# A Sqrt on ScalarE in the layer norm's head, bias products moved, and the last update piece in two halves

## The chip, the cores and the metric

One Trainium2 chip, all 8 cores, each with 4 of the 32 graphs. The metric is the device time in microseconds of the slowest core. The kernel before took 53.29 us, the median of three runs (53.02 to 53.31).

## The reference

For x (32 graphs, 256 nodes, 128 channels) and a 0/1 adjacency:

```python
h = jnp.maximum(_layernorm(x, axis=-1), 0.0)
x = x + gnn(h, adj)
# gnn, with xc = h transposed:
c = relu(bn1(conv1(xc)))                      # 1x1 convolution
x_conv = relu(bn2(conv2(c)) + xc)             # 17 taps
s = h @ w_se.T + b_se                         # 3 features
A = exp(-dist(s, s)) * mask
x_nmp = A @ relu(h @ w_msg.T + b_msg)
gi = [x_conv, x_nmp] @ w_ih.T + b_ih;  gh = h @ w_hh.T + b_hh
r = sigmoid(gi_r + gh_r);  z = sigmoid(gi_z + gh_z)
out = (1 - z) * tanh(gi_n + r * gh_n) + z * h
```

`_layernorm` is (x - mean) / sqrt(var + 1e-5).

## The kernel before, in words

Each core holds 1024 tokens (TOK) as eight tiles of 128 (TILES), in two halves of four. Nothing loops over blocks of work: the program is one straight line for each engine, its order written out by hand, with semaphores between the engines. 

**Transfers.** SyncE issues x groups 0 and 2 (two tiles each), `first_sb` (conv1 and message weights, vectors), the 17 taps `w2_raw`, the gate weights; then it waits for the taps and issues mask and residual, and at the end the four pieces of the output (L185 to L198). ScalarE issues x groups 1 and 3 and, once VectorE has zeroed `brow`, the bias row (L229 to L233).

**Head.** VectorE takes statistics (L355) and moments (L361) of four tiles, adds eps (`var_eps`, L365) and negates the mean (L366). GpSimd raises `var_eps` to -0.5 (L216). The tiles are then normalised: 0, 1, 4, 5, 6 by VectorE in one operation (L369), 2, 3, 7 by ScalarE in two, `centre` (L236) and `scaled` (L240). TensorE runs warm-up matmuls on `ones` (L602): 13, then 1 after the statistics, 1 after `var_eps`, 2 after `rstd`, each in two passes, so two records. It then transposes (L611) four tiles into a bank, which ScalarE evacuates with Relu to `h` (L244). The message bias is put into the message banks by two matmuls (L619) whose operand `brow_parts` VectorE splits into a rounded row and a low row (L442 to L447); they stand after the first transposes. Then come conv1 (L616) of half 0, the second transposes, message matmuls (L626), conv1 of half 1, the space features (L635), the rest of the messages. `conv1_evac` (L248) gives `c1`.

**Middle.** The 17 taps are worked in a form with fewer products: VectorE sums taps (`w2_sum`, L385) and takes differences of `c1` (`dif0` L474, `dif_ab`, `pair_ab` and so on). The first set runs in plain float32 (L597), the others as three products of a rounded high part and a low part (L592; high parts by ScalarE, low parts by VectorE, L382). VectorE's order is L465 to L516. Between them stand the hidden part of the candidate gate (L638), the distances (L653) whose Exp is ScalarE's (L253), and the aggregation of messages (L597, `aggregate`). `base_sum`, `own_sum` and `pair_sum` (L518 to L536) put conv2 together.

**Gates.** L749 to L765: reset gate in two halves, candidate in two, update gate in four pieces of 256 columns (PIECES, order 2, 3, 0, 1), each from a hidden, a content and an aggregate part. Then for each piece: `update_tanh` (ScalarE, L284), `kept` (L412) and `update` (L418) on VectorE, store (L196).

Of the kernel before, what the change touches and what calls it, by code (L numbers as in the profile page):

```python
# [4 lines left out]
P = 128  # L5
# [4 lines left out]
TILES = TOK // P  # L10
# [22 lines left out]
WARM_UP, WARM_STATS, WARM_VAR, WARM_RSTD = 13, 1, 1, 2  # L33
# [3 lines left out]
PIECES = [slice(k * QB, (k + 1) * QB) for k in (2, 3, 0, 1)]  # L37

# [10 lines left out]
def gnn_layer(nc, x_tok, x_chan, mask_t, first, bias_rows, w2, wg, out):  # L49
# [3 lines left out]
    with ctx:  # L53
# [3 lines left out]
        def sem(name):  # L57
# [6 lines left out]
        brow, brow_hi, brow_low_row = sb("brow", [P, P]), sb("brow_hi", [P, P], f32r), sb("brow_low_row", [P, P])  # L64
        brow_parts, ones_r = sb("brow_parts", [P, P], f32r), sb("ones_r", [P, P], f32r)
# [7 lines left out]
        minus_half = sb("minus_half", [P, TILES])  # L73
# [6 lines left out]
        var_eps, rstd = sb("var_eps", [P, TILES, 1]), sb("rstd", [P, TILES, 1])  # L80
# [28 lines left out]
        s_x, s_out = [sem(f"s_x{g}") for g in range(GROUPS)], [sem(f"s_out{q}") for q in range(len(PIECES))]  # L109
# [3 lines left out]
        pool_chain, ident_set, half_set, ones_set, ones_r_set, pad_set = (  # L113
            sem(n) for n in ("pool_chain", "ident_set", "half_set", "ones_set", "ones_r_set", "pad_set"))
# [3 lines left out]
        st_done, mom_done, var_done, mean_done, rstd_done, xn_done, ctr_done, xa_done = (  # L118
            sem(n) for n in ("st_done", "mom_done", "var_done", "mean_done", "rstd_done", "xn_done", "ctr_done", "xa_done"))
# [21 lines left out]
        rh_done, brow_zero, brow_hi_done, brow_low_done, bias_set, e_done, nk_done, y_done = (  # L141
            sem(n) for n in ("rh_done", "brow_zero", "brow_hi_done", "brow_low_done", "bias_set", "e_done", "nk_done",
# [41 lines left out]
        def _(sp):  # L184
# [9 lines left out]
            for q, at in enumerate(PIECES):  # L194
                sp.wait_ge(y_done, q + 1)
                sp.dma_start(out[:, at], final[:, at]).then_inc(s_out[q], 16)  # L196
            for q in range(len(PIECES)):
                sp.wait_ge(s_out[q], 16)  # L198

        @block.gpsimd  # L200
        def _(pool):
# [16 lines left out]
            pool.tensor_tensor(scale_c[:], tmp_c[:], minus_half[:, 0:2], ALU.pow).then_inc(scale_pow, 1)  # L218
# [9 lines left out]
        def _(act):  # L228
            for g in (1, 3):  # L229
                at = slice(g * GROUP, (g + 1) * GROUP)  # L230
                act.dma_start(xt[:, at], x_tok[g]).then_inc(s_x[g], 16)
            act.wait_ge(brow_zero, 1)
            act.dma_start(brow[0:2], bias_rows).then_inc(s_row, 16)  # L233
# [103 lines left out]
            for b in range(CORE_B):  # L337
                affinity(b)
# [8 lines left out]
            for q in range(len(PIECES)):  # L347
                update_tanh(q)
# [466 lines left out]
```

## Time and profile before

| what | us |
|---|---|
| median of three runs | 53.29 (53.02 to 53.31) |
| the profiled execution, its own time | 52.83 |
| its span, core by core, 0 to 7 | 50.5, 50.5, 50.6, 50.8, 50.9, 50.8, 50.5, 50.7 |
| TensorE matmuls busy | 45.2 (89% of the span) |
| VectorE busy | 40.7 (80%) |
| ScalarE busy | 25.2 (50%) |
| GpSimd busy | 4.7 (9%) |

The profile is of one execution; a span runs from a core's first to its last instruction. In rows, the first number is the start in us from the span's start, the second the time in us until the last instruction of the group ends; then engine (PE is TensorE, DVE VectorE, ACT ScalarE, POOL GpSimd, SPq and ACTq the issue of transfers), line, operation, written tile, arrow, read tiles, shapes, count, and in brackets the engine's idle time before it and what ended that. The profile's slices give the granted clock of TensorE as full in every slice.

### The profile page before, as it was taken

To read this page: it belongs to the slowest core of one execution; us is meant where nothing else is said; L and a number is where in the kernel's file an instruction comes from. 1 tells how busy PE (TensorE), PEld (TensorE's weight loads), DVE (VectorE), ACT (ScalarE), POOL (GpSimd) and SP (SyncE) were. 2 spreads that over 40 slices of the span, in tenths; PEclk is the share of its full clock that TensorE was granted. 3 is DMA by queue.
4 is the path that set the end of the run, shared out by engine and by line. 5 is a ranking of instruction groups with operands and counts; after the bars stand their busy time and mean duration, and the time that the engine had idled before them with its cause. 6 is when DMAs were issued, how large, how long until landed. Compare 5 with 4: busy or idle time off the path is not lost.

```text
span 50.7 us, 802 instructions; the slowest of 8 cores (50.5 to 50.9 us)
## 1 busy us (share of the span) xinstructions
PE 45.2 (89%) x282; PEld 39.0 (77%) x282; DVE 40.7 (80%) x100; ACT 25.2 (50%) x45; POOL 4.7 (9%) x14
## 2 busy tenths in 40 slices
PE   1999997999799999999999999999999999999000
PEld 1999854764688888899987999988888878998000
DVE  3239999968999999999999899999592494899810
ACT  0270667186999981899102930435405505753300
POOL 4400787400000000000000000000000000000000
PEclk9999999999999999999999999999999999999999
DMA  0499799941389870000000000000000000001441
GB/s 0 119 289 154 194 310 310 281 169 62 71 316 310 268 278 16 0 0 0 0 0 0 0 0 0 13 0 0 0 0 0 0 0 0 0 0 65 141 151 56
DMA packets 1879, 4.53 MB, mean 89 GB/s; under 512 B 210, under 2 KB 1364, under 8 KB 1620
## 3 DMA queue, kind: packets, MB, share of 16 engines
q1 hardware_dynamic: 1584, 4.23, 27.8%
q10 hardware_dynamic: 292, 0.26, 1.8%
q8 instruction: 2, 0.03, 0.3%
q14 instruction: 1, 0.01, 0.1%
HBM read 3.97 MB, written 0.52 MB: 88 GB/s over the span
## 4 chain that ended last, share of the span: by engine, by line
PE 66%; DMA 19%; DVE 4%; SPq 2%; issue 2%; ACT 1%; DVEq 0%
PE bank L592 44%; PE bank L597 19%; DMA w_raw<-w 19%; PE bank L653 2%; SPq L187 2%; DVE w_sum L385 1%; DVE dif L474 1%; ACT tz L284 1%; DVE cand L412 1%; DVE final L418 1%; SPq L188 1%; DVEq L417 0%
## 5 line engine op out<-in xcount | busy, mean ns | idle before, releaser
L602 PE MATMUL bank<-ones 128*128 128x128 f32 x34 | 5.8, 341 | 1.1 <-DVE ones L420 1.0
L602 PEld LDWEIGHTS bank<-ones 128*128 128x128 f32 x34 | 5.4, 251 | 1.2 <-DVE ones L420 1.0
L597 PE MATMUL bank<-dif,w_sum 128*128 128x256 f32 x16 | 3.9, 384 | 0.3 <-DVE dif L474 0.3
L592 PE MATMUL bank<-xa_hi,wa_hi 128*128 128x256 f32 x14 | 4.0, 285 | 0.0
L592 PE MATMUL bank<-xa_lo,wa_hi 128*128 128x256 f32 x14 | 4.0, 285 | 0.0
L592 PE MATMUL bank<-xa_hi,wa_lo 128*128 128x256 f32 x14 | 4.0, 284 | 0.0
L253 ACT ACTIVATE bank<-bank 128x512 f32<-128x512 f32 x4 | 2.1, 590 | 3.4 <-PE bank L653 3.4
L597 PE MATMUL bank<-mask,msg 128*128 128x256 f32 x16 | 3.6, 379 | 0.0
L597 PEld LDWEIGHTS bank<-dif,w_sum 128*128 128x128 f32 x16 | 2.9, 188 | 0.8 <-issue 0.4
L592 PE MATMUL bank<-xb_hi,wb_hi 128*128 128x256 f32 x12 | 3.5, 294 | 0.0
L592 PE MATMUL bank<-xb_hi,wb_lo 128*128 128x256 f32 x12 | 3.4, 286 | 0.0
L592 PE MATMUL bank<-xb_lo,wb_hi 128*128 128x256 f32 x12 | 3.4, 286 | 0.0
L597 PEld LDWEIGHTS bank<-mask,msg 128*128 128x128 f32 x16 | 3.0, 190 | 0.4
L385 DVE TENSOR_TENSOR w_sum<-w_raw 128x512 f32<-128x512 f32 x4 | 2.7, 685 | 0.6 <-DMA w_raw<-w 0.6
L355 DVE BATCH_NORM_STATS2 stats<-xt 128x6 f32<-128x128 f32 x8 | 1.8, 282 | 1.6 <-DMA xt<-x_tok 1.6
L592 PE MATMUL bank<-h_hi,wg_hi 128*128 128x512 f32 (+1 forms) x8 | 3.1, 386 | 0.0
L257 ACT ACTIVATE xc_hi<-xc 128x512 fp32r<-128x512 f32 x2 | 1.3, 632 | 3.5 <-DVE xc L535 3.5
L274 ACT ACTIVATE tr<-bank,bias_c 128x512 f32<-128x512 f32 x2 | 1.4, 692 | 2.9 <-PE bank L592 2.9
L395 DVE SCALAR_TENSOR_TENSOR tr<-tr,ghn 128x512 f32<-128x512 f32 x2 | 1.4, 692 | 1.7 <-ACT tr L274 1.7
L592 PE MATMUL bank<-h_lo,wg_hi 128*128 128x512 f32 (+1 forms) x8 | 2.7, 340 | 0.0
L592 PE MATMUL bank<-xc_hi,wg_lo 128*128 128x512 f32 (+1 forms) x8 | 2.7, 340 | 0.0
L592 PE MATMUL bank<-h_hi,wg_lo 128*128 128x512 f32 (+1 forms) x8 | 2.7, 339 | 0.0
(127 smaller groups left out, 126.2 us busy)
## 6 DMA issues: line engine op xcount, KB each, us to landing
w_raw<-w SPq DMA_DIRECT2D x1, 1088.0 KB, 9.5
mask<-mask_t SPq DMA_DIRECT2D x1, 1024.0 KB, 7.1
wg_raw<-wg SPq DMA_DIRECT2D x1, 576.0 KB, 10.4
res<-x_chan SPq DMA_DIRECT2D x1, 512.0 KB, 8.4
out<-final SPq DMA_DIRECT2D x4, 128.0 KB, 1.9
xt<-x_tok ACTq DMA_DIRECT2D x2, 128.0 KB, 3.5
xt<-x_tok SPq DMA_DIRECT2D x2, 128.0 KB, 2.9
first_sb<-first SPq DMA_DIRECT2D x1, 160.0 KB, 5.9
```

Of the source, the lines that this page charges most:

```text
L187: sp.dma_start(xt[:, at], x_tok[g]).then_inc(s_x[g], 16)
L188: sp.dma_start(first_sb[:], first).then_inc(s_first, 16)
L253: act.activation(bank[B_DIST[b]][:], bank[B_DIST[b]][:], ACT.Exp).then_inc(exp_done, 1)
L257: act.activation(xc_hi[:, halves(2 - c)], xc[:, halves(2 - c)], ACT.Relu).then_inc(xch_done, 1)
L274: act.activation(tr[:, halves(1 - c)], bank[B_R[c]][:], ACT.Tanh, bias=bias_c[:, 2:3], scale=0.5)\
L355: last = dve.bn_stats(stats[:, t], xt[:, t])
L385: dve.tensor_tensor(w2_sum[:, k], w2_raw[:, a:a + 13:4], w2_raw[:, b:b + 13:4], ALU.add).then_inc(done, 1)
L395: dve.scalar_tensor_tensor(tr[:, at], tr[:, at], 1.0, ghn[:, at], ALU.add, ALU.mult).then_inc(rg_done, 1)
L592: last = pe.matmul(out_, w, x, start=first and q == 0, stop=last_ and q == len(pairs) - 1)
L597: last = pe.matmul(out_, w, x, start=q == 0, stop=q == len(terms) - 1)
L602: pe.matmul(bank[B_WARM][:, 0:P], ones[:], ones[:], start=True, stop=True)
L653: last = pe.matmul(bank[B_DIST[b]][:, m * N_NODE:(m + 1) * N_NODE], factor[at, 0, m * P:(m + 1) * P], factor[at, 1], start=True, stop=True)
```

## The change

ScalarE takes the deviation, Sqrt(var + eps), straight from the moments, and VectorE takes its reciprocal; `var_eps` and GpSimd's power for the layer norm are gone (the power for the batch norms stays). Three of each four tiles are now VectorE's, one ScalarE's. VectorE normalises the first half before it takes statistics of x group 3. The bias row is issued between x groups 1 and 3, 32 rows of it (30 of zeros); its rounded copy is ScalarE's, and one VectorE operation gives its negative low form, with `minus_ones` as the other factor. Warm-up is 10, 1 and 1 matmuls. The second transposes come after the first pair of message matmuls. ScalarE asks for the table sets of Sqrt and Exp by two operations on `eps`. `dif0` is taken ahead of the tap sums, the second half's `h_hi` later, `base_sum(2)` after the affinities; the reset gate's parts are interleaved by half. The last piece of the update gate is finished as two parts of 128 columns (PARTS), and the last part's store is ScalarE's. `kept` and `update` go through parts (0, 1), (2), (3, 4).

```diff
 EPS = 1e-5
-WARM_UP, WARM_STATS, WARM_VAR, WARM_RSTD = 13, 1, 1, 2
+WARM_UP, WARM_STATS, WARM_MOMENTS = 10, 1, 1
 BANK = 512
...
+LAST = PIECES[-1]
+PARTS = [(q, at) for q, at in enumerate(PIECES[:-1])] + [
+    (len(PIECES) - 1, slice(LAST.start + k * QB // 2, LAST.start + (k + 1) * QB // 2)) for k in range(2)]
...
             sp.dma_start(res[:], x_chan).then_inc(s_res, 16)
-            for q, at in enumerate(PIECES):
-                sp.wait_ge(y_done, q + 1)
-                sp.dma_start(out[:, at], final[:, at]).then_inc(s_out[q], 16)
-            for q in range(len(PIECES)):
-                sp.wait_ge(s_out[q], 16)
+            for p, (q, at) in enumerate(PARTS[:-1]):
+                sp.wait_ge(y_done, p + 1)
+                sp.dma_start(out[:, at], final[:, at]).then_inc(s_out[p], 16)
+            for p in range(len(PARTS)):
+                sp.wait_ge(s_out[p], 16)
...
-            minus_half1 = minus_half[:].unsqueeze(2)
             pool.wait_ge(half_set, 1)
-            for k in range(2):
-                at = half_tiles(k)
-                pool.wait_ge(var_done, k + 1)
-                pool.tensor_tensor(rstd[:, at], var_eps[:, at], minus_half1[:, at], ALU.pow).then_inc(rstd_done, 1)
...
         def _(act):
-            for g in (1, 3):
+            def fetch_x(g):
                 at = slice(g * GROUP, (g + 1) * GROUP)
                 act.dma_start(xt[:, at], x_tok[g]).then_inc(s_x[g], 16)
-            act.wait_ge(brow_zero, 1)
-            act.dma_start(brow[0:2], bias_rows).then_inc(s_row, 16)
...
+            fetch_x(1)
+            act.dma_start(brow[0:FEAT], bias_rows).then_inc(s_row, 16)
+            fetch_x(3)
...
+            def deviation(k):
+                act.wait_ge(mom_done, k + 1)
+                act.activation(std[:, half_tiles(k)], moments[:, half_tiles(k), 1:2], ACT.Sqrt, bias=eps[:])\
+                    .then_inc(std_done, 1)
...
-            def update_tanh(q):
+            def update_tanh(p):
+                q, at = PARTS[p]
                 act.wait_ge(z_mm, q + 1)
-                act.activation(tz[:, PIECES[q]], bank[B_Z[q]][:, 0:width(q)], ACT.Tanh, bias=bias_c[:, 3:4], scale=0.5)\
-                    .then_inc(tz_act, 1)
...
-            act.wait_ge(mean_done, 1)
-            centre(2)
-            centre(3)
-            act.wait_ge(rstd_done, 1)
-            scaled(2, 1)
-            scaled(3, 2)
-            act.wait_ge(mean_done, 2)
-            centre(7)
-            h_evac(0)
-            act.wait_ge(rstd_done, 2)
-            scaled(7, 3)
-            h_evac(1)
+                start = at.start - PIECES[q].start
+                act.activation(tz[:, at], bank[B_Z[q]][:, start:start + at.stop - at.start], ACT.Tanh, bias=bias_c[:, 3:4],
+                               scale=0.5).then_inc(tz_act, 1)
...
+            act.wait_ge(eps_set, 1)
+            act.activation(set_of_sqrt[:], eps[:], ACT.Sqrt)
+            act.wait_ge(s_row, 16)
+            act.wait_ge(brow_zero, 1)
+            act.activation(brow_hi[:], brow[:], ACT.Copy).then_inc(brow_hi_done, 1)
+            for k in range(2):
+                deviation(k)
+                act.wait_ge(mean_done, k + 1)
+                centre(HALF_TILES * k + 3)
+                act.wait_ge(rstd_done, k + 1)
+                scaled(HALF_TILES * k + 3, k + 1)
+                h_evac(k)
             act.wait_ge(affine_chain, 6)
...
             act.activation(wg_hi[:, CON:AGG + 1], wg_raw[:, CON:AGG + 1], ACT.Copy).then_inc(wg_hi_done, 1)
+            act.activation(set_of_exp[:], eps[:], ACT.Exp)
             for b in range(CORE_B):
...
             cand_tanh(1)
-            for q in range(len(PIECES)):
-                update_tanh(q)
+            for p in range(len(PARTS)):
+                update_tanh(p)
+            act.wait_ge(y_done, len(PARTS))
+            act.dma_start(out[:, PARTS[-1][1]], final[:, PARTS[-1][1]]).then_inc(s_out[-1], 16)
...
                 at = half_tiles(k)
-                dve.tensor_scalar(var_eps[:, at], moments[:, at, 1:2], EPS, None, ALU.add).then_inc(var_done, 1)
                 dve.tensor_scalar(minus_mean[:, at], moments[:, at, 0:1], -1.0, None, ALU.mult).then_inc(mean_done, 1)
...
+            def norm_scale(k):
+                dve.wait_ge(std_done, k + 1)
+                dve.reciprocal(rstd[:, half_tiles(k)], std[:, half_tiles(k)]).then_inc(rstd_done, 1)
+                dve.wait_ge(rstd_done, k + 1)
...
             dve.memset(ones[:], 1.0).then_inc(ones_set, 1)
-            dve.memset(brow[:], 0.0).then_inc(brow_zero, 1)
+            dve.memset(eps[:], EPS).then_inc(eps_set, 1)
+            dve.memset(brow[FEAT:2 * FEAT], 0.0)
+            dve.memset(brow[2 * FEAT:P], 0.0).then_inc(brow_zero, 1)
             dve.memset(c1[:, :, :, 0:PAD], 0.0)
...
             dve.wait_ge(ones_set, 1)
-            dve.tensor_copy(ones_r[:], ones[:]).then_inc(ones_r_set, 1)
+            dve.tensor_scalar(minus_ones[:], ones[:], -1.0, None, ALU.mult).then_inc(minus_ones_set, 1)
...
             norm_stats(2)
+            norm_scale(0)
+            for t in (0, 1, 2):
+                norm_apply(t)
+            dve.wait_ge(brow_hi_done, 1)
+            dve.scalar_tensor_tensor(minus_brow[:], brow_hi[:].bitcast(f32), ident[:, 1:2], brow[:], ALU.mult, ALU.subtract)\
+                .then_inc(brow_set, 1)
             norm_stats(3)
             norm_moments(1)
-            dve.wait_ge(rstd_done, 1)
-            norm_apply(0)
-            norm_apply(1)
-            dve.wait_ge(s_row, 16)
-            dve.tensor_copy(brow_hi[:], brow[:]).then_inc(brow_hi_done, 1)
-            dve.wait_ge(brow_hi_done, 1)
-            dve.tensor_scalar(brow_low_row[:], brow_hi[:].bitcast(f32), ident[:, 1:2], None, ALU.mult)\
-                .then_inc(brow_low_done, 1)
-            dve.wait_ge(brow_low_done, 1)
-            dve.tensor_tensor(brow_parts[:], brow[:], brow_low_row[:], ALU.subtract).then_inc(bias_set, 1)
             dve.wait_ge(s_first, 16)
...
                 .then_inc(affine_chain, 1)
-            dve.wait_ge(rstd_done, 2)
+            norm_scale(1)
             for t in (4, 5, 6):
...
             h_lo_part(0)
-            h_hi_part(1)
+            dve.wait_ge(pad_set, 1)
+            dve.wait_ge(c1_act, 1)
+            dve.tensor_tensor(dif0[:], shifted(c1[:, 0], UC), twice(c1[:, 1, :, 0:UC]), ALU.subtract).then_inc(d0_done, 1)
...
             tap_sum(S23, 2, 3, s23_done)
-            dve.wait_ge(pad_set, 1)
-            dve.wait_ge(c1_act, 1)
-            dve.tensor_tensor(dif0[:], shifted(c1[:, 0], UC), twice(c1[:, 1, :, 0:UC]), ALU.subtract).then_inc(d0_done, 1)
             dve.wait_ge(s01_done, 1)
...
                 .then_inc(pab_done, 1)
+            h_hi_part(1)
             h_lo_part(1)
...
             base_sum(1)
-            base_sum(2)
             dve.wait_ge(s_mask, 16)
...
                 affinity(b)
+            base_sum(2)
             for c in (1, 2):
...
             change(1)
-            for q in range(len(PIECES)):
-                kept(q)
-                update(q)
+            for parts in ((0, 1), (2,), (3, 4)):
+                for p in parts:
+                    kept(p)
+                for p in parts:
+                    update(p)
...
 def message_bias(q):
-                pe.matmul(message_lot(q), ones_r[:], brow_parts[:].unsqueeze(1).to_broadcast([P, HALF_TILES, P]),
+                pe.matmul(message_lot(q), minus_ones[:], minus_brow[:].unsqueeze(1).to_broadcast([P, HALF_TILES, P]),
                           start=True, stop=False)
...
             warm(WARM_STATS)
-            pe.wait_ge(var_done, 1)
-            warm(WARM_VAR)
-            pe.wait_ge(rstd_done, 1)
-            warm(WARM_RSTD)
+            pe.wait_ge(mom_done, 1)
+            warm(WARM_MOMENTS)
             pe.wait_ge(ident_set, 1)
-            transpose_x(0, 2)
-            pe.wait_ge(ones_r_set, 1)
-            pe.wait_ge(bias_set, 1)
+            transpose_x(0)
+            pe.wait_ge(minus_ones_set, 1)
+            pe.wait_ge(brow_set, 1)
             for q in range(2):
...
             conv1(0)
-            transpose_x(1, 1)
-            for q in range(2):
-                messages(q, 0)
+            messages(0, 0)
+            transpose_x(1)
+            messages(1, 0)
             conv1(1)
...
-            reset_part(0, HID, hid, first=True)
+            for c in range(2):
+                reset_part(c, HID, hid, first=True)
             pe.wait_ge(wg_lo_done, 2)
-            pe.wait_ge(xcl_done, 1)
-            reset_part(0, CON, con)
-            reset_part(1, HID, hid, first=True)
+            for c in range(2):
+                pe.wait_ge(xcl_done, c + 1)
+                reset_part(c, CON, con)
             pe.wait_ge(agl_done, 2)
-            reset_part(0, AGG, agg, last_=True).then_inc(r_mm, 1)
-            pe.wait_ge(xcl_done, 2)
-            reset_part(1, CON, con)
-            reset_part(1, AGG, agg, last_=True).then_inc(r_mm, 1)
+            for c in range(2):
+                reset_part(c, AGG, agg, last_=True).then_inc(r_mm, 1)
 ...
                                  np.zeros((P, FIRST_PAD), np.float32)], axis=1),
-        "bias_rows": np.broadcast_to(a["b_msg"], (2, P)),
+        "bias_rows": np.concatenate([np.stack([a["b_msg"]] * 2), np.zeros((FEAT - 2, P), np.float32)]),
         "w2": a["conv2_w"].transpose(1, 2, 0),
...
     }

```

## Rows read from the trace of the kernel before

**Rows 1.** Core 4's header and span, over every answer for it

```profile
core 4 of [0, 1, 2, 3, 4, 5, 6, 7], span 50.9 us
```

**Rows 2.** Chain that ended last, core 4, in order: start us, us, what

```profile
1.04 6.83 PE bank L602 x34
...
9.08 1.10 PE bank L616 x2
...
10.62 0.89 PE bank L626 x8
...
14.09 6.08 PE bank L597 x28
```

**Rows 3.** Core 4: warm-up's line (ns min/median/max), order of time, stretch (clock third from last)

```profile
L602 PE MATMUL bank<-ones x21: 421/421/421, 1.6 to 5.9; 128*128 128x128 f32 x21
...
6.92 0.94 PE L602 MATMUL bank<-ones 128*128 128x128 f32 x7
...
1.00:7.60 6.60, 6.56 (x34) 6.56 (x35) 4.58 (x30) 2.96 (x6) 2.79 (x5) 1.00 0.86 214
```

**Rows 4.** Order of time, core 4, first half's head: start us, us, instruction

```profile
4.29 0.38 DVE L361 BATCH_NORM_AGGREGATE moments<-stats 128x2 f32<-128x6 f32 x4
...
4.78 0.16 DVE L366 TENSOR_SCALAR minus_mean<-moments 128x4 f32<-128x4 f32 x1
4.85 0.86 DVE L355 BATCH_NORM_STATS2 stats<-xt 128x6 f32<-128x128 f32 x4
4.98 0.69 ACT L236 ACTIVATE xt<-xt,minus_mean 128x128 f32<-128x128 f32 x2 [1.48 <-DVE minus_mean L366]
5.03 1.03 POOL L216 TENSOR_TENSOR rstd<-var_eps,minus_half 128x4 f32<-128x4 f32 x1 [2.90 <-DVE var_eps L365]
...
6.31 0.59 DVE L369 TENSOR_SCALAR xt<-xt,moments,rstd 128x128 f32<-128x128 f32 x2
...
7.70 0.60 PE L611 MATMUL bank<-ident,xt 128*128 128x128 f32 x4
```

**Rows 5.** Order of time, core 4, second half's head

```profile
10.01 0.60 PE L611 MATMUL bank<-ident,xt 128*128 128x128 f32 x4
...
10.65 0.60 ACT L244 ACTIVATE h<-bank 128x512 f32<-128x512 f32 x1 [1.43 <-PE bank L611]
```

**Rows 6.** Order of time, waits for transfers: core 3, then core 7

```profile
7.93 0.17 DVE L449 TENSOR_SCALAR tmp_c<-first_sb 128x2 f32<-128x2 f32 x1 [0.28 <-DMA first_sb<-first]
...
11.62 1.29 DVE L385 TENSOR_TENSOR w_sum<-w_raw 128x512 f32<-128x512 f32 x2 [0.58 <-DMA w_raw<-w]
```

**Rows 7.** Order of time, core 4, conv1's evacuation to own(1)

```profile
11.14 0.78 ACT L248 ACTIVATE c<-bank,bias_c,scale_c 128x512 f32<-128x512 f32 x1
...
18.62 1.34 DVE L382 TENSOR_TENSOR wa_lo<-w_raw,wa_hi 128x1152 fp32r<-128x1152 f32 x1
...
21.42 0.28 PE L592 MATMUL bank<-xa_hi,wa_hi 128*128 128x256 f32 x1
```

**Rows 8.** Order of time, core 4: table load, affinities, last aggregate part

```profile
2.22 1.28 ACT L236 ACT_TABLE_LOAD   x1 [2.22 <-issue]
...
23.59 0.83 ACT L336 ACTIVATE wg_hi<-wg_raw 128x768 fp32r<-128x768 f32 x1
...
27.79 2.05 ACT L253 ACTIVATE bank<-bank 128x512 f32<-128x512 f32 x4 [3.36 <-PE bank L653]
...
36.50 0.69 DVE L546 TENSOR_TENSOR agg_lo<-bank,agg_hi 128x512 fp32r<-128x512 f32 x1 [0.53 <-ACT agg_hi L270]
```

**Rows 9.** Core 4: tail in order of time; DMA issues with us to landing

```profile
47.12 0.47 ACT L284 ACTIVATE tz<-bank,bias_c 128x256 f32<-128x256 f32 x1 [0.59 <-PE bank L592]
...
48.16 0.42 DVE L418 SCALAR_TENSOR_TENSOR final<-cand,res 128x256 f32<-128x256 f32 x1
...
mask<-mask_t SPq DMA_DIRECT2D x1, 1024.0 KB, 4.8
...
out<-final SPq DMA_DIRECT2D x4, 128.0 KB, 1.9
```

More of the change, by code:

```diff
@@ L79, in gnn_layer @@
         stats, moments = sb("stats", [P, TILES, 6]), sb("moments", [P, TILES, 2])
-        var_eps, rstd = sb("var_eps", [P, TILES, 1]), sb("rstd", [P, TILES, 1])
+        std, rstd, eps = sb("std", [P, TILES, 1]), sb("rstd", [P, TILES, 1]), sb("eps", [P, 1])
+        set_of_sqrt, set_of_exp = sb("set_of_sqrt", [P, 1]), sb("set_of_exp", [P, 1])
         minus_mean = sb("minus_mean", [P, TILES, 1])
@@ L107, in gnn_layer @@
         B_R, B_IN, B_Z = (4, 5), (2, 0), (3, 1, 7, 6)
-        s_x, s_out = [sem(f"s_x{g}") for g in range(GROUPS)], [sem(f"s_out{q}") for q in range(len(PIECES))]
+        s_x, s_out = [sem(f"s_x{g}") for g in range(GROUPS)], [sem(f"s_out{q}") for q in range(len(PARTS))]
         s_first, s_row, s_w2, s_wg, s_mask, s_res = (
             sem(n) for n in ("s_first", "s_row", "s_w2", "s_wg", "s_mask", "s_res"))
-        pool_chain, ident_set, half_set, ones_set, ones_r_set, pad_set = (
-            sem(n) for n in ("pool_chain", "ident_set", "half_set", "ones_set", "ones_r_set", "pad_set"))
+        pool_chain, ident_set, half_set, ones_set, eps_set, pad_set = (
+            sem(n) for n in ("pool_chain", "ident_set", "half_set", "ones_set", "eps_set", "pad_set"))
         rows_done, minus_rows_done, twice_rows_done, base_f_done = (
@@ L117, in gnn_layer @@
         affine_chain, scale_pow = sem("affine_chain"), sem("scale_pow")
-        st_done, mom_done, var_done, mean_done, rstd_done, xn_done, ctr_done, xa_done = (
-            sem(n) for n in ("st_done", "mom_done", "var_done", "mean_done", "rstd_done", "xn_done", "ctr_done", "xa_done"))
+        st_done, mom_done, std_done, mean_done, rstd_done, xn_done, ctr_done, xa_done = (
+            sem(n) for n in ("st_done", "mom_done", "std_done", "mean_done", "rstd_done", "xn_done", "ctr_done", "xa_done"))
         tr_done, h_done, hh_done, hl_done, c1_mm, c1_act = (
@@ L140, in gnn_layer @@
                              "cand_done"))
-        rh_done, brow_zero, brow_hi_done, brow_low_done, bias_set, e_done, nk_done, y_done = (
-            sem(n) for n in ("rh_done", "brow_zero", "brow_hi_done", "brow_low_done", "bias_set", "e_done", "nk_done",
+        rh_done, brow_zero, brow_hi_done, brow_set, minus_ones_set, e_done, nk_done, y_done = (
+            sem(n) for n in ("rh_done", "brow_zero", "brow_hi_done", "brow_set", "minus_ones_set", "e_done", "nk_done",
                              "y_done"))
@@ L406, in change, with kept, update @@
                 dve.tensor_tensor(slots(cand[:, at]), slots(cand[:, at]), by_slot(h[:, at]), ALU.subtract).then_inc(e_done, 1)
-            def kept(q):
-                at = PIECES[q]
-                dve.wait_ge(tz_act, q + 1)
+            def kept(p):
+                q, at = PARTS[p]
+                dve.wait_ge(tz_act, p + 1)
                 dve.wait_ge(e_done, q // 2 + 1)
                 dve.scalar_tensor_tensor(cand[:, at], tz[:, at], 1.0, cand[:, at], ALU.subtract, ALU.mult).then_inc(nk_done, 1)
-            def update(q):
-                at = PIECES[q]
+            def update(p):
+                at = PARTS[p][1]
                 dve.wait_ge(rh_done, 2)
-                dve.wait_ge(nk_done, q + 1)
+                dve.wait_ge(nk_done, p + 1)
                 dve.scalar_tensor_tensor(final[:, at], cand[:, at], -0.5, res[:, at], ALU.mult, ALU.add).then_inc(y_done, 1)
             dve.memset(ones[:], 1.0).then_inc(ones_set, 1)
-            dve.memset(brow[:], 0.0).then_inc(brow_zero, 1)
+            dve.memset(eps[:], EPS).then_inc(eps_set, 1)
+            dve.memset(brow[FEAT:2 * FEAT], 0.0)
+            dve.memset(brow[2 * FEAT:P], 0.0).then_inc(brow_zero, 1)
             dve.memset(c1[:, :, :, 0:PAD], 0.0)
```

16 lines of the change are left out of this document (8 added, 8 removed).

## Prediction

> **What bounds the kernel now.** I read the spans of the cores first, then the chain that ended last on the slowest core, then the head and the tail in order of time. The slowest core is core 4, with a span of 50.9 us [rows 1]. Its chain is TensorE from the first warm-up matmul to the last gate matmul: 6.83 us of warm-up, a first conv1 at 9.08, and from 14.09 on one unbroken line of convolutions and gates [rows 2]. Whatever starts that line earlier moves the end, as long as nothing behind it becomes late; whatever only frees another engine does nothing.
>
> The reader should see why TensorE starts late. The two tiles that VectorE normalises end at 6.31 + 0.59 = 6.90 [rows 4], yet the first transpose starts at 7.70 [rows 4], because 34 warm-up records must first be worked off. Their starts lie 0.215 us apart at 421 ns each (21 of them from 1.6 to 5.9 us), the lower of the two clock levels (1.2 of 2.4 GHz); the last 7 take 0.94 us together [rows 3]. The granted clock reads 1.00 over this stretch too, so here the durations are the witness: the clock rose near 6.9 us, after TensorE had worked without a pause since 1.04. Until then 17 matmuls of warm-up are too many for core 4.
>
> **The head, first half (core 4).** Moments end at 4.67 and stay there. GpSimd's power, 5.03 to 6.06 [rows 4], goes. In its place ScalarE takes a Sqrt of 128x4, which no row shows: at least the 0.16 of VectorE's smallest operation, at most the 0.39 of a 128x128 activation (two end to end take 0.69) [rows 4]. I take 0.35, since the form is ScalarE's: 4.70 to 5.05. VectorE meanwhile does minus_mean and two statistics (four take 0.86) to about 5.26, then the reciprocal, taken as minus_mean's 0.16 [rows 4], so the Sqrt is mostly covered. The scale is there at 5.36 instead of 6.06. Three normalisations at 0.25 apart end near 6.23; ScalarE's one tile ends near 5.85.
>
> TensorE: 12 warm-up matmuls are 24 records. The row from 1.6 to 5.9 holds records 3 to 23 [rows 3], so the 24th starts near 6.1 and the transposes can start at 6.32. That is now just behind the data. Four transposes at the slow spacing, the last sped up if the clock rises as it did, end near 7.25; before, 7.70 + 0.60 = 8.30 [rows 4]. The first evacuation, 0.60 us, runs 7.27 to 7.87, and conv1 of the first half starts at 7.90 instead of 9.08. The two bias products, which stood between, need the split bias row: ScalarE copies it once it has landed, and one VectorE operation after the third normalisation ends near 6.55 (0.34, as one normalisation of 128x128 [rows 4]). They fit into TensorE's wait of 0.6 us for the evacuation; if that cover failed they would cost at most the 0.78 that lies between the old transposes' end and the old conv1.
>
> One transfer caps this: on core 3 first_sb lands only at 7.91 [rows 6], so conv1 starts at 7.93 there however early the rest is. The gain of 1.18 us is about all that can be had at this point.
>
> **The head, second half.** The new order puts one pair of message matmuls (half of the chain's 0.89 [rows 2]) ahead of the second transposes. conv1 takes 0.93 up to the next start (9.08 to 10.01), so the transposes start at 7.90 + 0.93 + 0.45 = 9.28 and end 0.60 later, 9.88 [rows 2, 5]. Their inputs are ready: the second Sqrt now queues behind the first evacuation (7.8 to 8.15), reciprocal by 8.3, three normalisations by 9.15. On core 3 the wait for first_sb is ahead of this on VectorE and costs nothing beyond it. The second evacuation starts at 9.90 instead of 10.65 [rows 5]. From its end to the convolutions the chain took 2.84 (11.25 to 14.09); I expect 2.8, since messages no longer delay conv1 by 0.09. So the line starts near 13.3 by the chain's count instead of 14.09: **0.8 us earlier**. The earlier tap sums need w2, latest on core 7, at 11.60 [rows 6]; one sum of 0.68 gives 12.3, ahead of TensorE.
>
> **Does the rest follow?** VectorE is busy without a gap after w2, so this is the main check. Its chain from the tap sums at 11.62 (core 7's start [rows 6], and core 4's too) to the last low part of the first tap set ends at 18.62 + 1.34 = 19.96, 8.3 later; TensorE wanted it at 21.42 [rows 7], a slack of 1.46. Now dif0 goes ahead of the sums and h_hi of the second half comes into their place; both are 512 to 544 columns, a sum's step is 0.6, so I set one against the other. dif0 waits for the conv1 evacuation, 0.49 after the second evacuation's start and 0.78 long [rows 5, 7]: 9.90 + 1.27 = 11.17, with 0.65 for dif0 the sums start at 11.83 and the last low part ends near 20.2. TensorE wants it at 21.42 - 0.8 = 20.6. Slack 0.4: it follows, but it would not follow a gain twice as large.
>
> Later, the aggregate's low part ends at 36.50 + 0.69 = 37.19 [rows 8], and TensorE's chain shows no wait for it. The new gate order puts three more matmuls ahead of its use, and base_sum(2) behind the affinities brings those one operation forward; both widen the slack. x group 3 is issued 0.5 later and used 1 us later; nothing. The wider bias transfer passes it on ScalarE's queue; nothing.
>
> **The second table.** Sqrt and Exp may not share a table. One load took 1.28 us [rows 8], ahead of everything. The second stands after 23.59 + 0.83 = 24.42; with 1.28 and a small Exp of 0.3 ScalarE is ready at 26.0, and the first affinity is wanted at 27.79 - 0.8 = 27.0 [rows 8]. Cost 0, cover 1.0. The Trainium skill, ScalarE: Activation LUTs, section "What ACT_TABLE_LOAD costs", counts a drain of about 1.38 us beside the load of about 1.28, and says that Exp and Sqrt are in different sets. By that rule, as an estimate, ScalarE would be ready at 27.4 and the sum would be 0.4 smaller if nothing hid it; the trace agrees on the load itself and cannot show the drain, as the next activation there waited for something else until 4.94. Even then 36 matmuls of the last tap set lie between the distances and the first use of an affinity, which covers a delay of 0.4.
>
> **The tail.** Before: tanh 47.12 to 47.60, product, sum 48.16 to 48.58, store, 1.9 us to landing [rows 9]. Halved operations save some 0.1 each (0.42 for 256 columns against 0.34 for 128 [rows 4, 9]), but the second half queues behind the first at every step: tanh to 47.78, product to 48.09, sum to about 48.50. That is 0.08 earlier; if the queueing ate all of it, 0, or 0.1 lost where an operation's fixed part is paid twice. The second store moves 64 KB instead of 128, from ScalarE's queue: landing gains from 0 (all of the 1.9 is fixed time) to 0.3 (the mask's 1024 KB landed in 4.8 [rows 9], which makes 0.6 for 128 KB, and half of it goes). I take 0.07, near the fixed end, as 1.9 for 128 KB is mostly not transfer by that rate. Together **0.15**; bounds -0.1 and 0.4.
>
> **Sum.** The profiled execution took 52.83 us (span 50.9 and 1.9 around it). 52.83 - 0.8 - 0.15 = 51.9, that is 1.8% less. It stands 0.46 below the median of 53.29; the same share of the median gives 52.3 us. The forecast's own bounds: a gain of 0.6 (tail -0.1, 0.1 lost in the head) to 1.6 (all of the first half's 1.18 kept, tail 0.4), 51.7 to 52.7.
>
> **Rivals.** *ScalarE as the new bound.* The first Sqrt queues behind the copy of the bias row, hence behind its landing, which no row shows. If it landed 1 us after the moments, or if table loads hold ScalarE longer than their own time, the head loses 0.4 to 0.6 on that core and the sum becomes 52.8. For it: the row before was issued late and there is no landing in the rows. Against: it is issued 0.5 earlier now, ahead of a group of x.
>
> *Nothing gained.* VectorE or the transfers of weights set the line's start after all, and the 0.8 reappears as a wait before own(1) or the gates: 53.2. Against it: the slacks above, 0.5 and more.
>
> *Slower: the clock.* TensorE does five warm-up matmuls fewer and then waits near 6.3 and again from 7.3 to 7.9. On a core whose clock has not risen by then (core 4: near 6.9) the rise could come much later. Work up to there would run at the lower rate; three us of that cost about 1.5. The sum turns to slower once it comes more than some 2 us later than now; at three, 53.8. Since the slowest of eight cores counts, one such core is enough. Against it: even core 4 is kept at work until 6.32 and by transposes until 7.25, past its rise.
>
> **Chances.** Forecast, with its bounds, 0.74; ScalarE's bound 0.10; nothing gained 0.09; clock 0.07. A measurement of this kernel tells about 0.5% (0.27 us) from no change. The forecast and most of the first rival lie beyond it: faster 0.82; same 0.12 (nothing gained and the rest of ScalarE's case); slower 0.06. The range reaches from 51.7 to 53.0: the forecast, ScalarE's case, and none of the clock's.
>
> **What would show it.** Right: first transposes starting near 6.3, first conv1 near 7.9, second evacuation near 9.9, convolutions without a gap from about 13.3, own(1) unwaited near 20.6, last store landing near 49.5 instead of 50.5 (48.6 + 1.9). Wrong: ScalarE's Copy of the bias row ending after the moments; a gap of TensorE before own(1) ended by VectorE; records of 421 ns after 8 us on any core; ScalarE ending TensorE's wait in the affinities.

## The result and the profile after

| | median, us | runs |
|---|---|---|
| before, same chip | 53.3 | 53.02 to 53.57 (4) |
| after | 56.63 | 56.21 to 57.01 (4) |

The ratio is 1.058 [1.047, 1.069]: slower by 3.3 us, where 52.3 was forecast. The profiled execution took 56.58 us. Medians here are of all runs, while the ratios, as a rule, leave out slow runs, those over 1.5% above the fastest of their kernel or with one die late at a lower clock. The list of the cores comes first:

```profile
core 1: 54.8 us, clock 0.969
core 2: 50.5 us, clock 1.000
core 3: 54.1 us, clock 0.968
```

Before, the eight spans lay within 0.4 us of each other; now they spread from 50.5 to 54.8, and the longest four have a mean granted clock near 0.97. Which cores are late changes from run to run, on both dies. The page of the slowest core says when the clock fell, and what its head waited for (slices of 1.37 us; then a group with its idle time; then issues with median us to landing):

```profile
PEclk9999999999755999999999999999999999999999
L368 DVE BATCH_NORM_STATS2 stats<-xt 128x6 f32<-128x128 f32 x8 | 1.8, 282 | 5.6 <-DMA xt<-x_tok 5.6
xt<-x_tok SPq DMA_DIRECT2D x2, 128.0 KB, 2.8
xt<-x_tok ACTq DMA_DIRECT2D x2, 128.0 KB, 5.8
```

The four transfers of x are equal, two by each queue. SyncE's land 2.8 us after issue; ScalarE's 5.8 is the middle of two very different ones, 2.8 us for x group 1 and 8.9 for the other. The chain of core 1, which stands beside [rows 2] (start us, us, what), names that other one:

```profile
1.65 8.88 DMA xt<-x_tok
...
10.55 0.50 DVE stats L368 x2
...
12.43 0.96 PE bank L628 x4
...
13.41 0.61 ACT h L251
...
14.06 1.83 PE bank L633 x2
15.89 1.01 PE bank L652 x8
16.90 1.52 PE bank L643 x8
18.42 6.08 PE bank L614 x28
...
51.32 0.63 ACT tz L293 x2
```

It is x group 3, issued by ScalarE at 1.65 behind the bias row. In the kernel before it was issued at 1.15. By the landings in the trace, us from the span's start:

```
core                    0     1     2     3     4     5     6     7
x group 3, before      5.5   4.7   5.4   4.8   4.6   5.8   4.9   5.3
x group 3, after       9.2  10.5   7.8   9.8   9.8   7.8   9.9   9.1
```

The unbroken line of convolutions starts at 18.42 instead of the forecast 13.3, 5.1 late. The second evacuation (13.41, forecast 9.90) is 3.5 late: from landing to evacuation the chain takes 2.9 us (10.53 to 13.41), so 9.90 was possible only with a landing by 7.0. The other 1.6 arise between evacuation and line, 5.0 us instead of 3.4. The windows of core 1 show why (us, PE busy, PE loads, VectorE, ScalarE, GpSimd, granted clock, DMA share, GB/s):

```profile
9.00:12.40 3.40, 0.02 (x1) 0.00 (x0) 1.72 (x12) 0.82 (x3) 0.52 (x1) 1.00 0.60 194
12.40:14.30 1.90, 1.63 (x9) 1.21 (x10) 1.83 (x10) 1.07 (x3) 0.98 (x3) 1.00 0.87 354
14.40:17.70 3.30, 3.30 (x14) 1.07 (x13) 2.90 (x6) 1.53 (x3) 0.00 (x0) 0.50 0.60 233
17.80:20.00 2.20, 2.20 (x14) 1.97 (x13) 2.17 (x5) 1.99 (x5) 0.00 (x0) 1.00 0.01 4
```

TensorE does nothing while it waits for x group 3. It is at work again from 12.43, and then the granted clock stands at 0.50, 1.2 GHz, from 14.35 to 17.77. conv1 then takes 1.83 instead of 1.10 [rows 2]. Cores 3, 4 and 6 show the same clock, from 13.5 to 13.9 on, for 3.4 us each.

From the line on all is as forecast: 18.42 to 51.32 is 32.9 us, before 33.0 [rows 2, 9]. And the first half of the head is, too. Here is the order of time on core 2, where group 3 landed at 7.8, as early as on any core, beside [rows 4]:

```profile
5.04 0.30 ACT L239 ACTIVATE std<-moments,eps 128x4 f32<-128x4 f32 x1 [0.67 <-DVE moments L374]
...
5.51 0.16 DVE L382 RECIPROCAL rstd<-std 128x4 f32<-128x4 f32 x1
...
6.32 0.94 PE L628 MATMUL bank<-ident,xt 128*128 128x128 f32 x4
...
7.02 0.71 PE L636 MATMUL bank<-minus_brow,minus_ones 128*128 128x512 f32 x2
7.30 0.60 ACT L251 ACTIVATE h<-bank 128x512 f32<-128x512 f32 x1 [1.16 <-PE bank L628]
7.83 0.49 DVE L368 BATCH_NORM_STATS2 stats<-xt 128x6 f32<-128x128 f32 x2 [1.00 <-DMA xt<-x_tok]
8.04 1.10 PE L633 MATMUL bank<-h,first_sb 128*128 128x512 f32 x2 [0.31 <-ACT h L251]
```

The transposes start at 6.32 (forecast 6.32), the evacuation at 7.30 (7.27), the bias products lie inside that wait, and conv1 starts at 8.04 (7.90). The last row says that conv1 waited for the evacuation; its other input, `first_sb`, had landed at 7.38. From the evacuation's end to conv1 it is 0.14, where the forecast had counted 0.03. Even here VectorE waits 1.00 us for x.

### The profile page after: what moved, and what is told of

Read it like the earlier page. It is cut to its first block, busy times and chain, and to the rows that moved or that the text cites. A ratio compares the mean times of both kernels' runs of the same rounds, so it can differ in the third digit from the quotient of the medians.

```text
span 54.8 us, 792 instructions; the slowest of 8 cores (50.5 to 54.8 us)
## 1 busy us (share of the span) xinstructions
PE 46.0 (84%) x272; PEld 38.4 (70%) x272; DVE 41.1 (75%) x103; ACT 27.4 (50%) x50; POOL 2.6 (5%) x12
## 4 chain that ended last, share of the span: by engine, by line
PE 70%; DMA 16%; DVE 4%; ACT 3%; ACTq 2%; issue 1%
PE bank L609 41%; PE bank L614 17%; DMA xt<-x_tok 16%; PE bank L633 3%; PE bank L643 3%; PE bank L670 2%; PE bank L652 2%; PE bank L628 2%; ACT tz L293 1%; ACT h L251 1%; DVE stats L368 1%; ACTq L234 1%; DVE final L435 1%; ACTq L231 1%; DVE moments L374 1%
## 5 line engine op out<-in xcount | busy, mean ns | idle before, releaser
L619 PE MATMUL bank<-ones 128*128 128x128 f32 x24 | 4.4, 364 | 1.0 <-DVE ones L437 1.0
L628 PE MATMUL bank<-ident,xt 128*128 128x128 f32 x8 | 1.8, 312 | 3.8 <-DVE xt L386 3.8
L619 PEld LDWEIGHTS bank<-ones 128*128 128x128 f32 x24 | 4.2, 275 | 1.0 <-DVE ones L437 1.0
L628 PEld LDWEIGHTS bank<-ident,xt 128*128 128x128 f32 x8 | 1.0, 140 | 4.6 <-DVE xt L386 3.6
L643 PEld LDWEIGHTS bank<-first_sb,h 128*128 128x128 f32 x16 | 2.5, 228 | 1.3 <-issue 1.3
L633 PE MATMUL bank<-h,first_sb 128*128 128x512 f32 x4 | 2.9, 823 | 0.4 <-ACT h L251 0.4
L406 DVE TENSOR_TENSOR mask<-bank,mask 128x512 f32<-128x512 f32 x4 | 2.5, 684 | 1.0 <-ACT bank L260 1.0
L239 ACT ACTIVATE std<-moments,eps 128x4 f32<-128x4 f32 x2 | 0.6, 297 | 4.5 <-DVE moments L374 4.5
```

What stands on the lines that cost most here:

```text
L406: dve.tensor_tensor(mask[:, b], bank[B_DIST[b]][:], mask[:, b], ALU.mult).then_inc(aff_done, 1)
L619: pe.matmul(bank[B_WARM][:, 0:P], ones[:], ones[:], start=True, stop=True)
L628: last = pe.transpose(bank[B_TRANS[k]][:, q * P:(q + 1) * P], xt[:, t], ident[:])
L633: pe.matmul(bank[B_CONV1[k]][:], w1_sb, h[:, halves(k)], start=True, stop=True).then_inc(c1_mm, 1)
L643: last = pe.matmul(o[:, i], h[:, j * HALF + b * P:j * HALF + (b + 1) * P], wm_sb, start=False, stop=i == HALF_TILES - 1)
```

## The experiments

There were three theories on the loss. **Queue position:** group 3, issued half a us later, meets `first_sb` and the taps `w2` on the DMA engines. **Bias row:** its 32 rows, or the copy on ScalarE, cost it. **Warm-up:** with five warm-up matmuls fewer the clock falls, whatever the transfers do. One more experiment was for the size of the clock's share. All ratios are against the kernel before, timed in the same call; the diffs show the lines that matter.

**The change's order of issue, alone, in the kernel before.**

```diff
         for g in (1, 3):
             act.dma_start(xt[:, at], x_tok[g]).then_inc(s_x[g], 16)
+            if g == 1:
+                act.dma_start(brow[0:FEAT], bias_rows).then_inc(s_row, 16)
```

> The kernel before, with one part of the change: 32 bias rows issued between x groups 1 and 3, so group 3 goes out near 1.65 instead of 1.15. Queue theory: group 3 lands at 7.8 to 10.5 us here too, VectorE's second statistics wait for it, the slowest core is 2 to 4 us longer: 55 to 57.5. If the loss comes from the rest of the change (Sqrt, fewer warm-up matmuls, new order), this run stays within 0.5 of 53.3.

58.99 us, 1.113 [1.102, 1.124], above the 55 to 57.5 that was expected. The bias transfer is 32 rows here too, and the two memsets of `brow` go with it; the warm-up is the old one. So one moved issue costs more than the whole change, without a shorter warm-up. Core 7's chain:

```profile
1.63 8.02 DMA xt<-x_tok
...
11.25 1.08 PE bank L613 x4
...
13.48 1.71 PE bank L618 x2
...
20.04 6.08 PE bank L599 x28
```

Group 3 lands at 6.7 to 9.8 over the cores, and most clocks are at 0.94 to 0.97. It costs more here than in the change, because in the old order VectorE takes the statistics of group 3 before it normalises the first half: even the first transposes wait for group 3, until 11.25, where the change has them at 6.32. The change's own reordering on VectorE thus softened the blow.

**Two rows instead of 32, in the same place.**

```diff
-            act.dma_start(brow[0:FEAT], bias_rows).then_inc(s_row, 16)
+            act.wait_ge(brow_zero, 1)
+            act.dma_start(brow[0:2], bias_rows).then_inc(s_row, 16)
...
```

> The changed kernel with two bias rows instead of 32 in the same place between x groups 1 and 3. If the order is what counts (group 3 issued 0.5 later), nothing changes: group 3 lands at 7.8 to 10.5 and the time stays at 55.5 to 57.5. If the 16 KB of the wider transfer are what delays it, group 3 lands near 5 to 6 and the time falls to 52 to 53.

55.66, 1.043 [1.032, 1.054]; group 3, issued at 1.73 to 1.78, still lands at 8.3 to 10.1. The size of the bias transfer is not the cause, or at most of a small part: the interval just overlaps the change's [1.047, 1.069]. The later issue is.

**The taps held back until group 3 has landed.**

```diff
+            sp.wait_ge(s_x[3], 16)
             sp.dma_start(w2_raw[:], w2).then_inc(s_w2, 16)
```

> The changed kernel; SyncE issues w2 (and the gate weights behind it) only when x group 3 has landed. Group 3 is still issued near 1.65 us, behind the bias row. If what delays it is w2's packets of 8.7 KB taking turns with its own of 1 KB, it now lands near 5 to 6.5 instead of 7.8 to 10.5, TensorE's gap before the second transposes goes and the clock holds; w2 instead lands some 3 us later, near 14, so the convolutions start near 15 to 15.5: 53.5 to 55.5, with all clocks near 1.0. If the later issue or the queue of ScalarE itself is at fault, group 3 lands as late as in the changed kernel and the sum is worse than 57.

Group 3, still issued at 1.65, now lands at 6.3 to 6.8 on all cores, below the 7.0 that the forecast needed. The time is 53.51, 1.005 [1.001, 1.010]: the taps themselves, issued at 6.3 to 6.9, are the new bound. Core 6, the slowest of the profiled execution:

```profile
1.65 4.94 DMA xt<-x_tok
...
6.61 7.60 DMA w_raw<-w
...
14.98 8.03 PE bank L615 x28
```

All clocks were expected to hold near 1.0; on some cores they did not. On core 6 TensorE waits from 13.0 to 14.98 for the taps, and the granted clock is 0.50 from 15.85 to 19.26; so the first tap set takes 8.03 us instead of 6.08. This execution took 55.12; two more of the eleven, at 55.04 and 55.63, also have one or two cores at 0.96 to 0.97. The ratio leaves these three out, and a fourth at 54.39 whose clocks held.

So it is the taps (with the gate weights behind them, which this edit holds back too) on which group 3 lost 1.4 to 4.3 us, core by core. It still lands 0.5 to 2.2 us later than in the kernel before; that part is left to its later issue and to `first_sb` beside it, and no run here splits it. The DMA packets of core 1 in the change say how the taps do it (counts per 0.5 us, and median ns of one packet):

```
from us   x group 3 (1 KB)   first_sb (1.25 KB)   w2 (8.5 KB)
5.0             27                 32                 5
5.5             11                  3                16
6.0              4                  2                17
6.5              6                  0                17
7.0              5                  0                24
ns              46                 55               328
```

As soon as the taps' packets run, group 3's, each seven times shorter, come through at 4 to 6 in half a us instead of 27, and the last six of its 128, from 7.5 on, at 0 to 2. The last one starts at 9.88, and the landing follows at 10.53. In the kernel before all of group 3's packets had passed by 4.3 us on core 4, and the taps began only at 4.2. The Trainium skill, DMA: Bandwidth & Descriptors, section "Queues, rings and completion order", says that each engine takes turns between the queue rows that have work, a packet at a time; its packet is a bundle of several descriptors. The trace agrees that packets of both queues pass in the same stretches: a second queue was no second road here. Why fewer short ones passed than one for one is not settled; the rows do not show which of them went as one bundle.

**Group 3 ahead of the bias row on ScalarE's queue.**

```diff
             fetch_x(1)
+            fetch_x(3)
             act.dma_start(brow[0:FEAT], bias_rows).then_inc(s_row, 16)
-            fetch_x(3)
```

> The changed kernel with one pair of lines swapped back: ScalarE issues x groups 1 and 3, then the bias row. Queue theory (the 0.5 us later issue puts x group 3 beside the big packets of first_sb and w2): group 3 lands near 4.6 to 5.8 us again on all cores, the second statistics wait no more, the 3.4 us gap of TensorE before the second transposes goes and with it the half clock; the bias row lands later than 4.5 instead, 5 to 7, and since Copy and Sqrt queue behind it the head loses 0.5 to 2 us; 52.5 to 54. Warm-up theory (the clock falls because five warm-up matmuls are gone, whatever the transfers do): some cores still show a clock near 0.97 and the time stays above 55.5.

55.59, 1.046 [1.033, 1.060]. A miss for the plain form of the first theory, which expected 52.5 to 54: group 3 lands at 4.8 to 6.1, and the time hardly improves. Taken alone this is what the warm-up theory expected. Core 0's chain:

```profile
1.64 5.80 DMA brow<-bias_rows
...
7.46 0.31 ACT brow_hi L301
7.77 0.20 ACT std L239
...
8.70 1.11 PE bank L628 x4
```

Now the bias row is the late transfer (5.4 to 7.4), and ScalarE's Copy waits for it with the first Sqrt behind it. On core 0 TensorE runs out of warm-up at 5.66 and waits until 8.70; on six cores the clock falls, between 7.3 and 8.7. This is the prediction's rival on ScalarE, but the transposes are up to 2.4 us late, not 0.5. The warm-up theory is settled below: with x group 3 on SyncE and the same short warm-up no clock falls in the head, and with the issue moved in the kernel before clocks fell under the long one.

**The same, with the copy moved behind the first half's work.** The Copy goes behind `scaled(3)` on ScalarE, the subtraction behind the second moments on VectorE.

> As the run before it, but the rounded copy of the bias row stands behind the first half's tile on ScalarE and the subtraction behind the second moments on VectorE, so nothing of the normalisation waits for the bias row. Queue theory: first transposes near 6.3, no gap, 52.0 to 52.8, the gain first forecast. Warm-up theory: above 55.5.

53.49, over a wide spread: runs at 52.26 and 52.77 with clocks near 1, runs at 54.21 and 55.33 with one or two cores at 0.922 to 0.967. The ratio of the first two is 0.988 [0.977, 0.999]; the median of all four is 1.007 of the kernel before (53.11), so this version gains nothing that can be relied on. The cover of a late bias row is thin.

**Group 3 issued by SyncE, third, ahead of `first_sb` and the taps.**

```diff
-            for g in (0, 2):
+            for g in (0, 2, 3):
...
             fetch_x(1)
             act.dma_start(brow[0:FEAT], bias_rows).then_inc(s_row, 16)
-            fetch_x(3)
```

> The changed kernel with x group 3 issued by SyncE, third in its queue, ahead of first_sb and w2; ScalarE issues group 1 and the bias row alone. Queue theory: group 3 lands near 4.5 to 6, the bias row near 4, w2 0.5 later than now (11.2 to 12.0 us), which VectorE's tap sums feel by at most 0.3; 52.0 to 52.9. If the issue of 0.5 us later as such were the cause, and not what is queued ahead, group 3 (issued near 1.65 as now) would land as late as now, 7.8 to 10.5, and the time would stay near 56.6.

51.98 (51.73 to 52.3), 0.978 [0.971, 0.985]; again in another call:

> The version with x group 3 on SyncE once more, as the partner of the two runs beside it on the same chip: 0.978 of the kernel before, 51.7 to 52.3 us.

51.91, 0.978 [0.974, 0.983]. **This version beats both kernels**, the one before by 2.2%. Group 3 is issued at 1.62, hardly earlier than in the change, but stands in the same queue ahead of the taps: it lands at 5.6 to 6.5, the bias row at 3.8 to 4.8. All spans are 49.7 to 49.9. Core 1's chain:

```profile
1.04 5.49 PE bank L618 x24
6.53 0.73 PE bank L627 x4
...
7.28 0.61 ACT h L250
...
8.02 1.10 PE bank L632 x2
...
10.04 0.61 ACT h L250
...
13.47 6.08 PE bank L613 x28
```

Forecast were 6.32, 7.27, 7.90, 9.90 and 13.3. (The chain counts the transposes from the end of the warm-up; the first one itself starts at 6.32.)

**The bias row on SyncE instead** (behind x group 2, ahead of `first_sb`; x1 and x3 on ScalarE, late copy as above).

> Another order: ScalarE issues x groups 1 and 3 as before, SyncE x groups 0 and 2, the 32 bias rows, then first_sb and w2; the bias copy stands behind the first half's tile on ScalarE. Group 3 lands near 4.8, the bias row near 5 to 6, nothing of the first half waits for it: 51.7 to 52.5, no slower than the version with x group 3 on SyncE. If the bias row lands after 6.5 it holds conv1 up and this is 0.3 to 1 slower.

53.39, where 51.7 to 52.5 was expected. The bias row lands at 5.2 to 6.6, and in three of the six runs (54.2 to 54.85) the clock falls on one or two cores. The ratio of the other three is 0.986 [0.980, 0.993], the median of all is 1.007 of the kernel before (53.01). In the profile it is core 5: group 3 lands there at 6.4, the bias row at 6.6, and the clock falls at 9.2. In all these orders, whichever of the x groups and the bias row is issued last lands last; in the third place on SyncE's queue group 3 can bear it and the bias row can't.

**TensorE's gap filled in the change.**

```diff
             messages(0, 0)
+            warm(8)
             transpose_x(1)
```

> The changed kernel with eight warm-up matmuls on ones between the first message pair and the second transposes, so TensorE works 1.8 us of the 3.4 us in which it waited on the slowest core. It takes the half clock apart from the late transfer. Late transfer alone costs what cores 0 and 2 show (conv line from 14.1 to 15.6 against 13.3), the half clock adds 2 to 2.8 on the cores near 0.97. If so the clocks come back to 0.99 and more and the slowest core to 52 to 53: time 54 to 55. If the clock falls for another reason (work at the start, not the gap), the clocks stay near 0.97 and the time at 56 and more.

55.38, 1.041 [1.032, 1.049], just above the 54 to 55 expected. Group 3 is as late (7.6 to 10.8), but all clocks are at 0.984 or more. Core 1, windows and chain:

```profile
14.40:17.70 3.30, 3.30 (x22) 2.05 (x23) 2.90 (x5) 2.69 (x6) 0.00 (x0) 1.00 0.95 281
```

```profile
1.64 9.17 DMA xt<-x_tok
...
13.70 0.61 ACT h L251
...
14.36 1.12 PE bank L633 x2
...
17.14 6.08 PE bank L614 x28
```

The clock stays at 1.00 and from evacuation to line it is 3.44 us again, not 5.01. The half clock thus costs 1.6 us on a core, and about 1 in the time of the kernel (1.2 by the medians, 0.9 by the ratios); the late transfer costs the rest. The filler is not free: where group 3 lands early, at 7.6 and 7.9 on cores 6 and 4, the spans are 52.0 and 51.5, against 50.5 for such cores in the change.

**Five warm-up matmuls back, in the good version.**

```diff
-WARM_UP, WARM_STATS, WARM_MOMENTS = 10, 1, 1
+WARM_UP, WARM_STATS, WARM_MOMENTS = 15, 1, 1
```

> The version with x group 3 on SyncE and 17 warm-up matmuls instead of 12, so the first transposes start near 7.7 on a core whose clock rises late. If the head's gain comes from the shorter warm-up, it is 0.6 to 1.1 us slower than the version beside it; if it comes from the quicker Sqrt alone, nothing changes. A gap-free head also says whether 12 matmuls endanger the clock: fewer cores below 0.99 here than beside it would be a sign.

52.83, 0.996 [0.992, 0.999]. Core 1's chain:

```profile
7.86 0.45 PE bank L627 x4
...
14.52 6.08 PE bank L613 x28
```

The transposes start at 7.86 instead of 6.53 and the line at 14.52 instead of 13.47. Of the gain of 1.1 us, 0.9 hangs on the shorter warm-up: the reading of [rows 2, 3], that TensorE's own queue held the head, was right.

**The old tail in the good version.** Update gate in four pieces, all stored by SyncE, as before.

> The version with x group 3 on SyncE, with the tail as before: four pieces, the last of 256 columns stored by SyncE. The forecast's tail term says 0.15 us slower than the version beside it (bounds: 0.1 faster, 0.4 slower).

53.26, 1.004 [1.000, 1.007]: the new tail is worth 1.3 us there, against 0.15 forecast. The last operations end 0.24 later (core 4 of both profiles); the rest is landing. Issues with median us to landing, on the page of the good version, then of this one:

```profile
out<-final SPq DMA_DIRECT2D x3, 128.0 KB, 2.2
```

```profile
out<-final SPq DMA_DIRECT2D x4, 128.0 KB, 2.8
```

The last store takes 2.2 to 3.2 us to land instead of 1.6 to 2.2. Among the packets of the last stores, at 47.3 to 48.4 us, lies one 8 KB packet of what the trace calls the instruction queue, here called the fetch; it takes 1.2 to 1.9 us on seven of the cores (0.6 on the eighth). In the good version it passes at 27.5 to 28.5, in the kernel before at 52.2 to 52.7, behind the end. Four runs on another chip (before 53.71 there; no intervals, and the good version was not among them) look at tail and fetch apart:

> The run with x group 3 on SyncE and the old tail once more, unchanged. If the slow landing belongs to the kernel: 53.0 to 53.5 and last stores landing 2.2 to 3.2 us after issue. If it was the chip or the hour: landings near 1.85, 52.0 to 52.3.

> The kernel before with the changed tail alone: parts of 128 columns at the end, the last stored by ScalarE. The forecast says 0.15 us faster than the kernel before (bounds 0.1 slower, 0.4 faster): 52.7 to 53.1. If splitting always saves over 1 us of landing: 51.9 or less.

> x group 3 on SyncE and the new parts, but the last part's store issued by SyncE too. If the second queue is what counts, this is 0.3 us or more slower than 51.9, since SyncE's issue of some 0.35 us lies between the last two stores; if the size of the last store counts, at most 0.2 slower: 51.9 to 52.1.

> x group 3 on SyncE and the old four pieces, the last of 256 columns stored by ScalarE. If the slow landing comes from the last 128 KB store standing behind the others in SyncE's queue, it goes and the time is 52.0 to 52.3; if it comes from the size, the time stays at 53.0 to 53.4.

What was expected of them is stated at the level of the chip before, where the kernel before took 53.01; 0.7 has to be added here. The old tail again gave 53.68, with last landings of 2.2 to 3.1 and the fetch at 47.9 to 49.1: it belongs to the kernel, not to a chip or a run. The kernel before with the new tail alone, whose fetch stays behind the stores, gave 53.08, 0.63 less; its profile shows 0.11 less of operations after the last matmul and 0.19 less of landing (1.65 against 1.84), 0.30 together, and the other 0.33 of the medians is not accounted for. The good version with all parts stored by SyncE gave 52.67, 0.981 of the kernel before, about the 0.978 of the good version itself: the second queue is worth little there. With the old pieces, the last stored by ScalarE, it was 52.85; the last store landed 1.8 to 2.4 us after issue, and the fetch came at 49.0 to 50.5. That the fetch causes the slow landing is supported by time and place: landings of 2.2 us and more on all cores only where it falls at 47.3 to 49.1, and 1.8 to 1.9 in the kernel before, with the same pieces and the same queue but the fetch behind the end. But moving the last store to ScalarE also moved the fetch, and no kernel here moved the fetch and nothing else, so it is not shown alone.

## Why the prediction was wrong

**The step that failed** stands under "Does the rest follow?": "x group 3 is issued 0.5 later and used 1 us later; nothing. The wider bias transfer passes it on ScalarE's queue; nothing." A wait was put at nothing, and no row of this transfer's landing was behind it. The landing was taken to move with the issue. It moved by 2.0 to 5.8 us, since 0.5 us later the queue beside it was sending first `first_sb` and then the taps. Moving this issue alone in the kernel before brought the loss; holding the taps back took 1.4 to 4.3 of the 2.0 to 5.8 away, and the other 0.5 to 2.2 stay with the later issue. The price on the slowest core: 3.5 us of waiting, and 1.6 for the clock behind it. The second "nothing", the wider bias transfer, held nearly: with two rows instead of 32 group 3 still landed at 8.3 to 10.1.

**The clock** was a rival at 0.07 and 53.8. The engine and the size per core (1.5; measured 1.6) came out right, in part by luck, for the mechanism was another: the rise came as before, at 3.9 to 7.1 us against 3.9 to 6.9. The clock fell later, behind a gap that the late transfer had made.

**The rest of the working held in the main** once the transfer was mended: 51.9 to 52.0 against 52.3, line at 13.47 against 13.3, Sqrt 0.30 against 0.35, reciprocal 0.16 as taken. That the sum came so near is partly luck. From the slowest core before to core 1 of the good version, the line starts 0.62 earlier where 0.8 was forecast (0.1 of the miss is the step to conv1, above), while the stretch from the line's start to the last tanh is 0.13 shorter and the end from there to the last landing 0.25, where nothing and 0.15 were forecast. The bias products lay in the evacuation's wait. The second table load was covered; order of time on core 2 after the change:

```profile
24.16 0.83 ACT L346 ACTIVATE wg_hi<-wg_raw 128x768 fp32r<-128x768 f32 x1
25.00 1.28 ACT L347 ACT_TABLE_LOAD   x1
...
26.30 0.20 ACT L347 ACTIVATE set_of_exp<-eps 128x1 f32<-128x1 f32 x1
...
27.84 1.56 ACT L260 ACTIVATE bank<-bank 128x512 f32<-128x512 f32 x3 [1.34 <-PE bank L670]
```

The load starts 0.01 us behind the operation before it, the next activation 0.02 behind the load, and ScalarE then waits 1.34 for TensorE's distances. Of the drain of about 1.38 us that the Trainium skill (ScalarE: Activation LUTs, section "What ACT_TABLE_LOAD costs") adds to the load, these rows have nothing; the measurement decides, and the sum by the rows was the right one.

**ScalarE as the new bound** did not show in the change, where the bias row went first, and did as soon as it went second. **Nothing gained** did not occur. **The tail** was mis-sized: 0.15 forecast within -0.1 to 0.4; in the profile of the kernel before with the new tail it is 0.30, in medians 0.63, and 1.3 in the good version, where the old tail has the fetch among its stores.

## What to carry to other kernels

Price a reordered issue by what the other queues send at its new place, not by its shift. Here a small transfer that slipped behind the start of a large one landed 2.0 to 5.8 us later, and the queue of the large one, ahead of it, was the safer place. A wait on TensorE in the head is paid twice when the clock falls after it (3.5 and 1.6 us here); read landing and granted clock together, core by core. And before crediting a change at the end, look where the fetches of the instruction queue fall.

## What the runs showed of the hardware that was not expected

- Beside 8.5 KB packets of 328 ns, another queue's 1 KB packets of 46 ns came through at 4 to 6 in 0.5 us, instead of 27.
- On core 1 the granted clock fell to 0.50 for 3.4 us after TensorE had idled for 3.4 us, although it was at work again 1.9 us before the fall.
- The instruction queue's 8 KB packet takes 0.3 to 0.6 us at 27.5 to 28.5 us, where no large transfer runs. Among the stores of the old tail it takes 1.2 to 1.9 on seven cores, and 0.7 to 1.5 when that kernel is run again. The two places are 20 us apart, with only the tail of the program changed.
- From the end of a table load to the next activation it is 0.02 us for the second load (above) and 0.01 for the first, core 2 again:

```profile
2.13 1.28 ACT L298 ACT_TABLE_LOAD   x1 [2.13 <-issue]
...
3.42 0.20 ACT L298 ACTIVATE set_of_sqrt<-eps 128x1 f32<-128x1 f32 x1
```
